# A two-FFN-and-scan layer on eight cores: the front in another order, and the chunk-end decays by way of a DRAM scratch

**Profile.** One profiled execution on the slowest core, in us unless ns is written; L12 is line 12 of the kernel. 1 busy time (PEld: TensorE's weight loads), 2 busy tenths in 40 slices (PEclk: granted clock), 3 DMA queues, 4 the chain that ended last, 5 costly groups with the idle time before them and its releaser, 6 DMA issues. The chain is left out here.

```text
span 108.4 us, 2123 instructions; the slowest of 8 cores (106.5 to 108.4 us)
## 1 busy us (share of the span) xinstructions
PE 93.9 (87%) x769; PEld 60.1 (55%) x769; DVE 81.3 (75%) x209; ACT 64.7 (60%) x125; POOL 34.6 (32%) x49
## 2 busy tenths in 40 slices
PE   5976699999976999999989999997999999999200
PEld 2323278778745867844544352863658767786100
DVE  0586798968969699899899788689665675298920
ACT  4414999995962857899993771234019942973000
POOL 2050000003022260048599859954502040020200
PEclk9999999999999999999999999999999999999955
DMA  3989999100000000000000000000000000000230
GB/s 86 262 254 307 309 339 299 43 0 3 9 0 0 0 6 0 0 0 0 0 0 0 0 0 0 0 9 3 0 0 0 0 6 0 0 6 3 99 101 12
DMA packets 1167, 5.84 MB, mean 54 GB/s; under 512 B 128, under 2 KB 128, under 8 KB 640
## 3 DMA queue, kind: packets, MB, share of 16 engines
q1 hardware_dynamic: 1152, 5.66, 17.2%
HBM read 5.13 MB, written 0.52 MB: 52 GB/s over the span
## 5 line engine op out<-in xcount | busy, mean ns | idle before, releaser
L664 DVE SCALAR_TENSOR_TENSOR gates<-g,fc_s,gates 128x512 f16<-128x512 f32 x16 | 11.7, 748 | 5.2 <-ACT gates L410 5.2
L286 POOL TENSOR_TENSOR g_rstd<-g_eps,neg_half 128x2 f32<-128x2 f32 x4 | 3.2, 800 | 34.1 <-DVE g_eps L689 34.1
L1037 PE MATMUL ps_a<-xhi,w_fc_tern 128*128 128x256 f16 x52 | 11.9, 273 | 0.6 <-DVE w_fc_tern L743 0.4
L1039 PE MATMUL ps_a<-xlo,w_fc_tern 128*128 128x256 f16 x52 | 11.8, 273 | 0.0
L400 ACT ACTIVATE g<-ps_a,fc_s 128x512 f32<-128x512 f32 x13 | 8.7, 675 | 5.0 <-PE ps_a L1039 5.0
L410 ACT ACTIVATE gates<-g,fc_s 128x512 f16<-128x512 f32 x16 | 11.4, 719 | 0.4
L1083 PE MATMUL ps_q<-ones_f 128*128 128x512 f16 x27 | 8.2, 438 | 2.3 <-POOL w_proj_tern L275 1.3
L281 POOL TENSOR_TENSOR xrstd<-xvar,neg_half 128x2 f32<-128x2 f32 x6 | 4.7, 782 | 14.5 <-DVE xvar L639 14.5
L1071 PE MATMUL ps_p<-w_proj_tern,gates 128*128 128x257 f16 x64 | 8.5, 276 | 0.0
L1071 PE MATMUL ps_q<-w_proj_tern,gates 128*128 128x257 f16 x64 | 8.5, 275 | 0.0
L1269 PE MATMUL ps_c<-tail_sb,ygT 128*128 128x256 f32 x32 | 8.1, 392 | 0.0
(11 more groups left out here) (195 smaller groups left out, 228.4 us busy)
## 6 DMA issues: line engine op xcount, KB each, us to landing
w_in_raw<-in_w_in SPq DMA_DIRECT2D x1, 1344.0 KB, 14.7
tail_sb<-in_tail SPq DMA_DIRECT2D x1, 1042.0 KB, 17.4
w_fc_raw<-in_w_fc SPq DMA_DIRECT2D x1, 1024.0 KB, 8.7
w_proj_raw<-in_w_proj SPq DMA_DIRECT2D x1, 1024.0 KB, 11.3
out<-x SPq DMA_DIRECT2D x2, 256.0 KB, 3.9
front_sb<-in_front SPq DMA_DIRECT2D x1, 320.0 KB, 3.3
front_sb<-in_front SPq DMA_DIRECT2D x1, 256.0 KB, 3.5
```

The lines of the kernel that those rows point to most:

```text
L286: nc.gpsimd.tensor_tensor(g_rstd[:, r % 2, :], g_eps[:, r % 2, :], neg_half[:, :], ALU.pow).then_inc(s_grs, 1)
L664: nc.vector.scalar_tensor_tensor(pair_view(glo, r, j), halves(g[:, i % 3, :]), g_scale, pair_view(ghi, r, j), ALU.mult, ALU.subtract).then ...
L1037: nc.tensor.matmul(bank[:, b * HALF:(b + 1) * HALF], w_fc_tern[:, k, cols], xhi[STAGE[u]][:, k, tok], start=(k == 0), stop=False)
L1039: last = nc.tensor.matmul(bank[:, b * HALF:(b + 1) * HALF], w_fc_tern[:, k, cols], xlo[STAGE[u]][:, k, tok], start=False, stop=(k == KX - 1))
```

**Old kernel.**

| what | value |
|---|---|
| time, median of 3 runs | 109.52 us (109.47 to 109.8) |
| the profiled execution's own time | 110.3 us |
| its span on the slowest core | 108.4 us (the eight cores: 106.5 to 108.4) |
| busy over the span: PE, DVE, ACT, POOL | 93.9 us (87%), 81.3 (75%), 64.7 (60%), 34.6 (32%) |
| 10 to 25 us: PE, DVE, ACT, POOL busy | 13.53, 12.71, 14.50, 0.00 of 15 us |
| 35 to 50 us: the same | 15.00, 13.52, 12.00, 4.81 of 15 us |
| 50 to 60 us: the same | 9.49, 9.29, 7.93, 8.79 of 10 us |
| granted TensorE clock until 85 us | 1.00 of full speed |
| `end_exp` computed on ScalarE; first product of neighbouring chunk-end decays read by VectorE | 46.89 us; 57.55 us |
| second sum over partitions (L1107) on TensorE | starts at 16.34 us, 0.23 us idle before it for DVE (0.51 on the weight side) |
| products with the diagonal (L1193) on TensorE | 50.51 to 51.93 us |
| last compute instruction ends; span ends | 103.65 us; 108.4 us |

**Task.**

```python
# u: (8, 512, 256), one sequence for each core
x = u
x = x + 0.5 * ffn(layernorm(x), w_fc, w_proj)
x = x + attn(layernorm(x), ...)
x = x + 0.5 * ffn(layernorm(x), w_fc, w_proj)

def ternarize_weights(w):                  # used by both linears of ffn
    gamma = mean(abs(w))                   # over the whole matrix
    return sign(round(w / (gamma + EPS))) * gamma
def bitlinear(x, w):                       # w: 1024x256 and 256x1024
    return layer_norm(x) @ ternarize_weights(w).T
def ffn(x, w_fc, w_proj):
    return bitlinear(gelu(bitlinear(x, w_fc)), w_proj)

def attn(u, ...):                          # a state space scan: 64 heads of 8, state of 128
    z, xBC, dt_raw = split(u @ in_proj_w.T, [512, 512 + 768])
    xBC = silu(conv + conv_b)              # causal, 4 taps, each channel by itself, 768 channels
    x, B, C = split(xBC, [512, 512 + 128])
    dt = softplus(dt_raw + dt_bias)
    dA = dt * -exp(A_log)
    # in chunks: inside a chunk (C B^T * L) Xdt, and between chunks
    #   state = state * exp(sum of dA over the chunk) + B^T Xdt
    #   Y_off = C state exp(dA_cum)
    y = (Y_diag + Y_off + x * D) * silu(z)
    return (y * rsqrt(mean(y * y) + EPS) * norm_weight) @ out_proj_w.T
```

**Change tried.** Sums: the two partial sums of absolute values are added by two accumulating products into one PSUM column, which the threshold and the scales read directly; the reduce goes. The second sum is issued behind the fourth block of the first half. The first ternary write is done in two halves, and the first block's products wait for one each. Order on VectorE: the statistics of the scan's first rows move ahead of the last `hidden(1, 3)`, and one tap of block 0 ahead of `normed(3)`. First rows: the transposes go to two banks, one for each half of the features, ScalarE copies each by itself, and the first products wait for the copy of their own feature half. The exponential in softplus comes ahead of the Relu. The chunk-end decays are written to a scratch in DRAM and read back to all partitions; the diagonal, its two products and the copy go, and GpSimd multiplies neighbours in three instructions. The last two output tiles are sent as one transfer each, the first of them from ScalarE's queue.

```diff
...
 TAIL_FIELDS, TAIL = [], 0
-for _name, _size in (("causal", P), ("chunk_keep", HALF), ("spread", DI), ("head_ident", HEADS), ("dt_bias", 1), ("a_log", 1),
+for _name, _size in (("causal", P), ("chunk_keep", HALF), ("spread", DI), ("dt_bias", 1), ("a_log", 1),
                      ("d_rep", HEADS), ("norm_w", XB), ("conv_b", CB), ("conv_w", CB * TAPS), ("w_out", XB * DM)):
...
         dt, da, cs, csm, grow, shrink, shrink_dt = [sb(n, [P, HALF]) for n in ("dt", "da", "cs", "csm", "grow", "shrink", "shrink_dt")]
-        mid, end_exp, end_diag = sb("mid", [P, CPH]), sb("end_exp", [P, CPH]), sb("end_diag", [P, CPH, HEADS])
+        mid, end_exp = sb("mid", [P, CPH]), sb("end_exp", [P, CPH])
         low, beyond, n_beyond = sb("low", [P, 1]), sb("beyond", [P, 1]), sb("n_beyond", [1, 1], i32)
-        decayT, endT, hopT = sb("decayT", [P, 4 * P]), sb("endT", [P, CPS, HEADS]), sb("hopT", [P, HOPS, HEADS])
+        decayT, endT, hopT = sb("decayT", [P, 4 * P]), sb("endT", [P, 2, HEADS, CPH]), sb("hopT", [P, CPS, HEADS])
+        end_dram = nc.dram_tensor("end_dram", (P, CPH), f32, kind="Internal").ap()
         bT, cb, xs, xd = sb("bT", [P, 2, DS]), sb("cb", [P, 2, P]), sb("xs", [P, 2, DI]), sb("xd", [P, 2, DI])
...
         ps_cb, ps_bT, ps_o = ps_c[:, 0:P], ps_c[:, P:2 * P], ps_c[:, 2 * P:2 * P + DM]
+        ps_rows = [ps_n[:, 0:HALF], ps_s[:, 0:HALF]]
         ps_tot, ps_colsum, ps_dt = ps_c, ps_y[:, 0:DM], ps_c[:, 0:HALF]
...
         s_dz, s_gz = sem("s_dz"), sem("s_gz")
+        l_end, l_endT = sem("l_end"), sem("l_endT")
         s_skip, s_yg, s_sq, s_rb, s_rr, s_pg, s_ygT, s_po, s_x2, s_out = (
...
             return decayT[:, at:at + HEADS]
+
+        def turned_before(u):
+
+            return u - (u > 2)
...
             sp.dma_start(tail_sb[:, :], tail).then_inc(l_tail, 16)
-            for h in range(2):
-                sp.wait_ge(s_x, TILES + (h + 1) * HT)
-                sp.dma_start(out[:, h * HT * DM:(h + 1) * HT * DM], flat(x3)[:, h * HT * DM:(h + 1) * HT * DM]).then_inc(s_out, 16)
-            sp.wait_ge(s_out, 16 * 2)
+            sp.wait_ge(s_exps, 3)
+            sp.dma_start(end_dram, end_exp[:, :]).then_inc(l_end, 16)
+            sp.wait_ge(l_end, 16)
+            sp.dma_start(endT[:, :, :, :].rearrange("p h k c -> p (h k c)"),
+                         end_dram.rearrange("p c -> (p c)").unsqueeze(0).to_broadcast([P, P * CPH])).then_inc(l_endT, 16)
+            sp.wait_ge(s_x, TILES + HT)
+            sp.dma_start(out[:, 0:HT * DM], flat(x3)[:, 0:HT * DM]).then_inc(s_out, 16)
+            sp.wait_ge(s_x, 2 * TILES)
+            sp.dma_start(out[:, (TILES - 1) * DM:TILES * DM], flat(x3)[:, (TILES - 1) * DM:TILES * DM]).then_inc(s_out, 16)
+            sp.wait_ge(s_out, 16 * 3)
...
                 else:
-                    pool.wait_ge(l_tail, 16)
-                    pool.wait_ge(s_exps, 3)
-                    nc.gpsimd.tensor_tensor(end_diag[:, :, :], end_exp[:, :].unsqueeze(2).to_broadcast([P, CPH, HEADS]),
-                                            head_ident_sb[:, :].unsqueeze(1).to_broadcast([P, CPH, HEADS]), ALU.mult).then_inc(s_diag, 1)
                     pool.wait_ge(s_sdt, 1)
...
             scan_gate(1)
-            pool.wait_ge(s_eTc, 2)
-            nc.gpsimd.tensor_tensor(hopT[:, :, :], endT[:, 0:HOPS, :], endT[:, 1:CPS, :], ALU.mult).then_inc(s_hopT, 1)
+            pool.wait_ge(l_endT, 16)
+            end_by_chunk = endT[:, :, :, :].rearrange("p h k c -> p h c k")
+            hop_by_chunk = hopT[:, :, :].rearrange("p (h c) k -> p h c k", h=2)
+            for h in range(2):
+                nc.gpsimd.tensor_tensor(hop_by_chunk[:, h, 0:CPH - 1, :], end_by_chunk[:, h, 0:CPH - 1, :], end_by_chunk[:, h, 1:CPH, :],
+                                        ALU.mult).then_inc(s_hopT, 1)
+            nc.gpsimd.tensor_tensor(hop_by_chunk[:, 0, CPH - 1, :], end_by_chunk[:, 0, CPH - 1, :], end_by_chunk[:, 1, 0, :],
+                                    ALU.mult).then_inc(s_hopT, 1)
             skip_gate(0)
...
-                act.wait_ge(s_xT, u + 1)
+                act.wait_ge(s_xT, turned_before(u) + 1)
                 h = u % 2
...
                 nc.scalar.activation(dst[:, :, part], halves(rows_bank(u)), ACT.Copy).then_inc(s_xhi, 1)
+
+            def high_of_first_rows():
+
+                for k in range(KX):
+                    act.wait_ge(s_turn, k + 1)
+                    nc.scalar.activation(xm[:, k, 0:HALF], ps_rows[k], ACT.Copy).then_inc(s_rows, 1)
...
             nc.scalar.activation(a_log_sb[:, :], a_log_sb[:, :], ACT.Exp).then_inc(s_expa, 1)
-            high(2)
+            high_of_first_rows()
...
             nc.scalar.activation(dt_abs[:, :], ps_dt, ACT.Abs, bias=dt_bias_sb[:, 0:1]).then_inc(s_dta, 1)
+            act.wait_ge(s_dta, 1)
+            nc.scalar.activation(dt_exp[:, :], dt_abs[:, :], ACT.Exp, scale=-1.0).then_inc(s_dte, 1)
             nc.scalar.activation(dt_pos[:, :], ps_dt, ACT.Relu, bias=dt_bias_sb[:, 0:1]).then_inc(s_dta, 1)
-            act.wait_ge(s_dta, 2)
-            nc.scalar.activation(dt_exp[:, :], dt_abs[:, :], ACT.Exp, scale=-1.0).then_inc(s_dte, 1)
             tap(0, 1)
...
             silu(5, FULL)
-            act.wait_ge(s_eT, 3)
-            nc.scalar.activation(endT[:, :, :].rearrange("p c h -> p (c h)"), ps_n[:, :], ACT.Copy).then_inc(s_eTc, 1)
             gate_z(0)
...
             top(3, 3)
+            act.wait_ge(s_x, 2 * TILES - 1)
+            act.dma_start(out[:, HT * DM:(TILES - 1) * DM], flat(x3)[:, HT * DM:(TILES - 1) * DM]).then_inc(s_out, 16)
...
                 dve.wait_ge(s_rstd, u + 1)
-                since(dve, s_xT, u - 1)
+                if u == 4:
+                    dve.wait_ge(s_turn, KX)
+                else:
+                    since(dve, s_xT, turned_before(u - 1))
                 for e in range(HT):
...
                 if r >= 4:
-                    dve.wait_ge(s_out, 16 * 2)
+                    dve.wait_ge(s_out, 16 * 3)
                 for e in range(HT):
...
-            def threshold(s, tot, red, thr, at):
+            def threshold(s, tot, thr, at):
                 dve.wait_ge(tot, 1)
-                nc.vector.tensor_reduce(s[:, 0:1], ps_tot[:, at:at + 2], axis=AX.X, op=ALU.add).then_inc(red, 1)
-                dve.wait_ge(red, 1)
                 half = 0.5 / (DM * HID)
-                nc.vector.tensor_scalar(s[:, 1:2], s[:, 0:1], half, FFN_EPS / 2, ALU.mult, ALU.add).then_inc(thr, 1)
+                nc.vector.tensor_scalar(s[:, 1:2], ps_tot[:, at:at + 1], half, FFN_EPS / 2, ALU.mult, ALU.add).then_inc(thr, 1)
                 dve.wait_ge(thr, 1)
...
             magnitude(w_fc_mag[:, 1, :], w_fc_raw[:, 1, :], fc_abs[:, 1:2], s_abs)
-            threshold(fc_s, s_tot, s_red, s_thr, 0)
-
-            def fc_ternary(j):
-
-                cols = slice(2 * j * P, 2 * (j + 1) * P)
+            threshold(fc_s, s_tot, s_thr, 0)
+
+            def fc_ternary(j, b=None):
+
+                cols = slice(2 * j * P, 2 * (j + 1) * P) if b is None else slice((2 * j + b) * P, (2 * j + b + 1) * P)
                 dve.wait_ge(s_sign, j + 1)
...
-            fc_ternary(0)
-            nc.vector.tensor_scalar(fc_scale, fc_s[:, 0:1], 1.0 / (DM * HID * XSCALE), None, ALU.mult).then_inc(s_fcs, 1)
-            nc.vector.tensor_scalar(fc_s[:, 5:6], fc_s[:, 0:1], 1.0 / (DM * HID), LEAST, ALU.mult, ALU.max).then_inc(s_fcs, 1)
+            fc_ternary(0, 0)
+            fc_ternary(0, 1)
+            nc.vector.tensor_scalar(fc_scale, ps_tot[:, 0:1], 1.0 / (DM * HID * XSCALE), None, ALU.mult).then_inc(s_fcs, 1)
+            nc.vector.tensor_scalar(fc_s[:, 5:6], ps_tot[:, 0:1], 1.0 / (DM * HID), LEAST, ALU.mult, ALU.max).then_inc(s_fcs, 1)
             fc_ternary(1)
...
             nc.vector.scalar_tensor_tensor(g_square, fc_s[:, 6:7], 1.0 / (GTOP * GTOP * HID), fc_s[:, 6:7], ALU.mult, ALU.mult).then_inc(s_fcs, 1)
-            threshold(proj_s, s_tot2, s_red2, s_thr2, 4)
+            threshold(proj_s, s_tot2, s_thr2, 4)
             dve.wait_ge(s_fcs, 7)
-            nc.vector.tensor_scalar(proj_s[:, 3:4], proj_s[:, 0:1], 0.5 / (DM * HID), None, ALU.mult).then_inc(s_thr2, 1)
+            nc.vector.tensor_scalar(proj_s[:, 3:4], ps_tot[:, 4:5], 0.5 / (DM * HID), None, ALU.mult).then_inc(s_thr2, 1)
...
             added(0)
+            stats(2)
             hidden(1, 3)
-            stats(2)
             normed(2)
...
             added(1)
-            stats(3)
-            dve.wait_ge(s_expa, 1)
-            nc.vector.tensor_scalar(neg_a[:, :], a_log_sb, -1.0, None, ALU.mult).then_inc(s_prep, 1)
-            normed(3)
-
-            def taps(i, h):
+            def taps(i, h, first_tap=1, last_tap=TAPS - 1):
                 m = XBC_ORDER[i]
-                for d in range(1, TAPS):
+                for d in range(first_tap, last_tap + 1):
                     if d == 1:
...
+            stats(3)
             dve.wait_ge(l_tail, 16)
-            taps(0, 0)
+            dve.wait_ge(s_expa, 1)
```

(68 more changed lines are left out.)

**Predicted.** TensorE was taken to set the pace up to about 50 us. Terms 0.6 + 0.25 + 0.3 + 0.1 + 0.3 + 0.4 made about 1.95 us, taken as 1.8: 107.7 us, range 106.8 to 108.9.

**Effect.** Change in run time: +4.6%.

The changed kernel took 114.91 us (median of 5 runs, 113.77 to 117.64) against 109.57 us for the kernel before; the ratio is 1.046, with a 95% interval of 1.041 to 1.051. It is slower, where 107.7 us had been forecast. The 117.64 us belongs to a run in which the two cores that set its time had a lower granted clock (0.86 and 0.87); the ratio leaves such runs out, and the other four took 113.77 to 115.34 us.

What follows compares the result with a forecast made beforehand.

Steps and rivals of the forecast that it cites:

- the transfers would be in time: Scan start: two small scratch transfers expected in time between end_exp at 47 us and 53.8 us; 3.9 us each would miss by 1 us.
- strongest other way: Scan: dependent transfers take 9 us or more, POOL blocks, scan 2 us late, ending about 110.2 us; no separate chance given.
- the 1.8 us of gains: Whole kernel: terms of about 1.95 us, taken as 1.8 after some loss behind VectorE and POOL in the scan.
- The first sums: First sums: no reduce, split ternary write, PSUM summing cost and second sum moved; TensorE starts earlier, 0.6 us counted.
- The filled wait: Transition: VectorE's 0.80 us wait for the reciprocal root filled with a 0.75 us block; about 0.25 us left as gain.
- The rows by halves: Transition: copying rows by feature halves lets the first product start after half of the 0.60 us copy; 0.3 us.
- The dt chain: Transition: the reordered exponential brings dt about 0.4 us forward, of which 0.1 us was counted.
- The diagonal: Scan start: removing its 1.4 us of TensorE products gives nothing, since VectorE's taps end later.
- ScalarE's copy: Scan start: ScalarE loses a 0.58 us copy ahead of gates the first chunk waits for; 0.3 us counted.
- The end: Output: the last transfer is halved, saving 0.4 us of its 3.9 us.

**Why the prediction was wrong.**

**The main cause.** The two dependent transfers through DRAM took 8.2 to 10.2 us on the eight cores (the 2 KB write 2.1 to 6.0 us, the 256 KB read 4.0 to 6.2 us), and GpSimd, whose list runs in order, stood still for them for 1.7 to 3.7 us before it could turn to gates and state products that do not need them. GpSimd then had no slack (9.83 of 10 us busy from 60 to 70 us), so tile 2's state product came 1.3 to 3.7 us late and, where the clock held, the last feed-forward with it, one to one. Before, GpSimd had been idle for 1.39 us ahead of that product; on the slowest core, instructions that now ran beside VectorE and took 1.31 us longer used that up. TensorE waited 2.2 us for that product on seven of the eight cores, and on four of them its granted clock fell to the lower level for a while, which cost 1.6 to 3.0 us more. With the wait taken away and the transfers still made the kernel took 109.5 us (ratio 1.000); with the scratch alone in the kernel before it took 113.6 us; with 3.2 us of useless work on GpSimd in the kernel before, and no scratch, it took 114.06 us. With GpSimd's wait moved behind two gates that do not need the transfers it took 110.19 us.

**The step that failed: the transfers would be in time.** The prediction gave the two transfers the 6.9 us from the chunk-end decays (`end_exp`) at 46.9 us to GpSimd's products at 53.8 us, noted that at 3.9 us each, which it took as the most, they would miss that by 1 us, and set this aside because "these are small". Two things are wrong with that. The read was not small: broadcast to 128 partitions it moves 256 KB, as much as the output transfer that the 3.9 us came from, and it took 4.0 us at the least. And size was no guide for the write: 2 KB took up to 6.0 us. The forecast's own bound was on the wrong side of the budget, and should have set the likeliest case. The Trainium skill, in "DMA: Bandwidth & Descriptors", section "Anatomy of one DMA — SWDGE (gpsimd) path", puts a fixed cost of about 2 us on a transfer whatever its size, most of it the wait for the receipt. Those figures are for another queue than the one used here. In this case the quickest write of 2 KB took 1.7 us, which is near it, but others took up to 6.0 us, three times that, so a floor of this kind does not serve as a forecast.

**The price of being late was under-sized too.** The prediction named the right mechanism as its strongest other way (the transfers take 9 us or more, GpSimd stands in front of the hop decays, the scan comes 2 us late) and priced it at 110.2 us. It measured 114.9 us: the price still counted the 1.8 us of gains, none of which reached the end; the kernel's time is that of its slowest core, and the lateness varied by 2.4 us between the cores; and the fall of the clock was not in the sum.

**The first sums: 0.6 us forecast, 0.2 us measured.** From VectorE's sum of absolute values to the first feed-forward product it took 2.97 us before and 2.75 us after (core 1). The first half of the ternary write did start the products sooner. But the reduce that went was paid back by the second accumulating product. Core 1 before, then after:

```profile
11.39 0.38 PE L1101 MATMUL ps_c<-fc_abs,ones_sb 128*128 128x2 f32 x2 [0.84 <-DVE conv L727]
...
12.20 0.75 DVE L743 SCALAR_TENSOR_TENSOR w_fc_tern<-conv,fc_s,sz 128x512 f16<-128x512 f32 x1
```
```profile
11.44 0.60 PE L1140 MATMUL ps_c<-fc_abs,ones_sb 128*128 128x1 f32 x4 [1.04 <-DVE conv L749]
...
12.28 0.88 DVE L765 SCALAR_TENSOR_TENSOR w_fc_tern<-conv,fc_s,sz 128x256 f16<-128x256 f32 x2
```

The ternary write starts 2.08 us after the sum of absolute values began (at 10.12 us) before and 2.12 us (from 10.16 us) after.

**The filled wait: 0.25 us forecast, nothing measured.** The normed rows of the scan start 21.4 us after the sum of absolute values before and 21.5 us after. VectorE's block did fit into the wait for the reciprocal root, and the root started 0.4 us earlier (20.3 us after the sum instead of 20.7). But it then took 1.12 us on GpSimd instead of 0.69 us, with VectorE at work beside it:

```profile
30.31 0.74 DVE L688 SCALAR_TENSOR_TENSOR gates<-g,fc_s,gates 128x512 f16<-128x512 f32 x1
30.48 1.12 POOL L294 TENSOR_TENSOR xrstd<-xvar,neg_half 128x2 f32<-128x2 f32 x1 [3.77 <-DVE xvar L660]
```

The Trainium skill's "GPSIMD Engine Reference", section "Key points", says that GpSimd shares its SBUF interfaces with VectorE and contends with instructions there that have two SBUF inputs. The trace agrees: VectorE's block has two, `g` and `gates`, and GpSimd's instruction took 0.43 us longer beside it.

**The rows by halves: 0.3 us forecast, 0.4 us measured, and lost again.** The first scan product did start 23.3 us after the sum of absolute values instead of 23.7 us. But the second half's normed rows were not earlier (27.5 us after that sum, before 27.4), and TensorE, which had not waited for them before, now did:

```profile
38.42 0.66 PE L1051 MATMUL ps_n<-front_sb,xn 128*128 128x128 f32 x4 [0.43 <-DVE xn L675]
```

This gave the 0.4 us back. From there TensorE's list was gapless up to the scan and came out where it had been: with the scratch undone and the diagonal put back its transposes of the decays started at 49.49 us, before at 49.53 us. The dt chain did end 0.5 us earlier (forecast 0.4, of which 0.1 was counted; which of the changes did it was not tried), and with the diagonal put back VectorE then waited for TensorE with it (0.84 us, before 0.33).

**The diagonal: nothing forecast for its products, 0.3 us for ScalarE's copy.** The products were on the path to VectorE's first state product after all. Without them, and with nothing waiting for the transfers, it came 0.9 us earlier, counted from the first sums (52.99 us against 54.09 us on the clock of the trace). The next stage took it back: VectorE's gate and GpSimd's scaling for the first output tile, which now overlapped other work, took 0.99 us longer together, and GpSimd's product for tile 2 moved only from 64.07 to 63.84 us. The kernel took 109.5 us that way, as before, so nothing of the 0.3 us reached the end either.

**The end: 0.4 us forecast, nothing measured.** From the last compute instruction to the end of the span it took 3.5 us in the median of the cores before and 3.6 us after. The last 128 KB took 2.7 to 3.1 us to land; the 256 KB before had taken 2.6 to 3.9 us (the median of two on each core), and the 3.9 us that the forecast started from was the slowest core's. Halving the bytes did not shorten the end.

**What to carry to other kernels.**

A round trip through DRAM is two waits in a row, and where it replaces work of a few microseconds on chip, the bound from the nearest transfer of the trace has to fit the budget on the slowest core; if it does not, the likeliest case is that it is late. Look at what stands behind the wait in the list of the engine that waits: here 2.2 us of independent gates moved ahead of it turned 114.9 us into 110.2 us. Slack that an engine has before the change is only there afterwards if its instructions do not take longer in their new company. The engine with the lowest busy share over the whole span can be the one without slack in the stage that counts, so read its busy time there before adding work or a wait to it.

**What the runs showed of the hardware.**

- The same 2 KB write from 128 partitions to DRAM, issued on each core 46 to 48 us after its own start, took 1.7 to 6.0 us, and the read back to 128 partitions (256 KB) 3.5 to 6.6 us. The two often made up for each other on a core (2.1 and 6.2 us; 6.0 and 4.1 us). Why the write varies so was not tried.
- With the same wait the granted clock fell on some cores and not on others. In the changed kernel TensorE waited 2.2 us for GpSimd's product on seven cores, and the clock fell on four of them; with the scratch alone it waited 2.2 us on six, and the clock fell on three; with GpSimd kept busy instead it waited 2.2 us on all eight, and the clock fell on seven. Where the wait was 0.7 us or less it fell on none. On core 6 of the changed kernel it was at 1.2 GHz from about 66.7 to 73.5 us. What decides it was not settled.
- With GpSimd and VectorE at work together both were slower: GpSimd's scaling of a 128x1 tile 0.51 to 0.64 us instead of 0.19, VectorE's addition of two 128x512 tiles 1.12 to 1.74 us instead of 0.69 to 0.82.
